# A fused two-FFN and attention block on eight cores: new instruction orders and PSUM banks, late waits first, weights loaded three rows a partition, epsilon in the squaring, six of eight key masks on GpSimd, the last tile in three pieces

### What does this kernel compute?

```python
def ffn(x):                       # weights 352x128, 352x128, 128x352
    gate = fp4_linear(x, w_gate)  # fp4_linear: blocks of 16 along the last axis of x and w are
    y = fp4_linear(x, w_up)       # scaled by max|.|/6, rounded to the grid 0 .5 1 1.5 2 3 4 6,
    h = silu(gate) * y            # scaled back, then multiplied
    return fp4_linear(h, w_down)

def attention(x):                 # 512 tokens, 16 query heads, 4 key/value heads of 8
    q, k, v = split(x @ w_qkv)
    q, k = rope(l2_norm(q)), rope(l2_norm(k))
    scores = where(causal, q @ k.T / sqrt(8), -1e30)
    return (softmax(scores) @ v) @ w_o

x = x + 0.5 * ffn(layernorm(x))   # x: 8 sequences of 512x128, one per core
x = x + attention(layernorm(x))
x = x + 0.5 * ffn(layernorm(x))   # layernorm: (x - mean) / sqrt(var + 1e-5)
```

### What was edited?

- Every engine's list is in a new order, and the table of PSUM banks is new. Within an operation the wait that is expected last now stands first.
- The gate and up weights are loaded as 118 partitions of three adjacent rows each (352 rows and a repeat of the last), where each partition had three rows that lay 128 apart; the copy out of PSUM after the transposes puts the columns back in order. The first tile of x is now issued from ScalarE's queue, ahead of the up weights.
- Epsilon is no longer added to the variance by an instruction (`var_x`, `var_a`): the square's bias is sqrt(1e-5/128), and the centred values of a row sum to nought, so the accumulated sum of squares holds the epsilon.
- The mask of the diagonal steps 1, 2 and 3 is no longer added on TensorE; GpSimd sets the hidden probabilities to 0 after the exp (`hide_later`, six instructions of 128x1024), and the products with the values wait for that. Step 0 stays on TensorE.
- The last tile of the second FFN goes in pieces of 128, 128 and 96 hidden columns, where it had 256 and 96.
- Several operations change engine (the letters of the signals: V DVE, A ACT, G POOL, P PE).

```diff
--- before.py
+++ after.py
+    WP = -(-FF // FC)
...
-    PIECES = [(0, 0, 352), (1, 0, 352), (2, 0, 352), (3, 0, 352), (4, 0, 352), (5, 0, 352), (6, 0, 352), (7, 0, 256), (7, 256, 96)]
+    PIECES = [(0, 0, 352), (1, 0, 352), (2, 0, 352), (3, 0, 352), (4, 0, 352), (5, 0, 352), (6, 0, 352), (7, 0, 128), (7, 128, 128), (7, 256, 96)]
...
-    SCORE_BANK = (6, 0, 6, 2, 6, 4, 6, 0, 4, 6, 0, 4, 0, 4, 6, 4, 6, 0, 4, 6)
...
+    SCORE_BANK = (4, 6, 2, 0, 4, 2, 6, 4, 6, 2, 6, 0, 2, 6, 0, 6, 2, 0, 2, 0)
...
-        s_wdiv = Signal("w_divided", "VGG")
+        s_wdiv = Signal("w_divided", "GGG")
...
-        s_xdeq = Signal("x_quantised", "G" * 8)
...
+        s_xdeq = Signal("x_quantised", "GGGGVGGG")
...
-        s_hdiv = Signal("h_divided", "GGGVGGGVG")
...
+        s_hdiv = Signal("h_divided", "GGGGGGGVVG")
...
-        s_hdeq = Signal("h_quantised", "GGGVGGGVV")
...
+        s_hdeq = Signal("h_quantised", "GVVGGGGGVV")
...
-        s_var = Signal("x_variance", "GGGVVGVV")
-        s_xrs = Signal("x_scale_back", "V" * 8)
+        s_xrs = Signal("x_scale_back", "GGGGVVVG")
...
-        s_rot = Signal("rotated", "VVGV")
-        s_kn = Signal("k_normed", "VGVV")
-        s_qn = Signal("q_normed", "VVVV")
...
+        s_rot = Signal("rotated", "GVGV")
+        s_kn = Signal("k_normed", "VVGV")
+        s_qn = Signal("q_normed", "GVGG")
...
-        s_klo = Signal("k_low", "VVVG")
-        s_qlo = Signal("q_low", "VVGV")
...
+        s_klo = Signal("k_low", "GVVV")
+        s_qlo = Signal("q_low", "VVVG")
...
-        s_kTe = Signal("kT_evacuated", "VAVV")
+        s_kTe = Signal("kT_evacuated", "AVVV")
...
-        s_sel = Signal("keys_hidden", "P" * 8)
+        s_sel = Signal("keys_hidden", "PPGGGGGG")
...
+        weight = lambda buf, n, w: cols(buf, n, w)[0:(WP, WP, P)[n]]
...
+        last_rows = lambda buf, n: cols(buf, n, FP)[WP - 1:WP].rearrange("p (c k) -> p c k", c=FC)
+        last_row = lambda w: w[FF - 1:FF, :].unsqueeze(1).to_broadcast([1, FC, P])
+        by_chunk = lambda ap, n: ap if n == 2 else ap.rearrange("k (c p) -> k c p", p=P)[:, :, 0:WP]
...
-            sp.dma_start(wraw[:, 0:FP - P].rearrange("p (c k) -> p c k", k=P),
-                         w_gate[0:FP - P, :].rearrange("(c p) k -> p c k", p=P)).then_inc(l_gate, 16)
-            sp.dma_start(xd[:, 0, :], xv[:, 0, :]).then_inc(l_x0, 16)
+            sp.dma_start(wraw[0:WP - 1, 0:FP], w_gate[0:whole, :].rearrange("(p c) k -> p (c k)", c=FC)).then_inc(l_gate, 16)
+            sp.dma_start(last_rows(wraw, 0), last_row(w_gate)).then_inc(l_gate, 16)
...
-                pool.memset(eps[:, :], NORM_EPS).then_inc(eps_made, 1)
+                pool.memset(eps_root[:, :], (NORM_EPS / D) ** 0.5).then_inc(eps_made, 1)
...
-            def var_x(u):
+            def root_x(u):
                 pool.wait_ge(*s_sqv.done(u))
-                pool.tensor_tensor(vareps[:, u:u + 1], var[:, u:u + 1], eps[:, 0:1], ALU.add).then_inc(s_var.of(u), 1)
-            def root_x(u):
-                pool.wait_ge(*s_var.done(u))
+                if u == 0:
+                    pool.wait_ge(half_made, 1)
                 pool.tensor_tensor(rstd[:, u:u + 1], vareps[:, u:u + 1], half[:, 0:1], ALU.pow).then_inc(s_rstd.of(u), 1)
+            def back_x(u):
+                pool.wait_ge(*s_rstd.done(u))
+                pool.wait_ge(*s_xscale.done(u))
+                pool.tensor_tensor(cols(xscale_r, u, XB), cols(xscale, u, XB), rstd[:, u:u + 1].to_broadcast([P, XB]),
...
+            def norm_q(t):
+                pool.wait_ge(*s_rot.done(t))
+                pool.wait_ge(*s_rinv.done(t))
+                pool.tensor_tensor(heads(cols(qn, t, H * HD)), heads(cols(rot, t, HK * HD))[:, 0:H, :],
+                                   spread(cols(rinv, t, HK)[:, 0:H], HD), ALU.mult).then_inc(s_qn.of(t), 1)
...
+            def hide_later(n):
+                t, pair = n // 2, n % 2
+                m = STEPS.index((t, t))
+                pool.wait_ge(*s_exp.done(2 * m + pair))
+                chunk = cols(probs, m % RING * 2 + pair, PAIR * J * P).rearrange("p (h q) -> p h q", q=P)
+                pool.affine_select(out=chunk, in_=chunk, compare_op=ALU.is_ge, fill=0.0, base=0,
+                                   pattern=[[0, PAIR * J], [1, P]], channel_multiplier=-1).then_inc(s_sel.of(n), 1)
+            identity(); attention_constants(); divide_blocks(qw, 0); root_x(0); divide_blocks(qw, 1); back_x(0)
+            dequantise(qw, 0); dequantise(qx, 0); root_x(1); dequantise(qw, 1); back_x(1); root_x(2); root_x(3)
+            dequantise(qx, 1); back_x(2); divide_blocks(qw, 2); dequantise(qx, 2); back_x(3); dequantise(qx, 3)
+            divide_blocks(qh, 0); dequantise(qw, 2); dequantise(qh, 0); divide_blocks(qh, 1); divide_blocks(qh, 2)
+            divide_blocks(qh, 3); root_a(0); rope_cos(0); rope_sin(0); rotate(0); dequantise(qh, 3); rope_cos(1)
+            root_a(1); norm_q(0); rope_sin(1); low_k(0); root_a(2); rope_sin(2); rope_cos(2); root_a(3); rotate(2)
+            norm_q(2); norm_k(2); rope_sin(3); hide_later(2); hide_later(3); rope_cos(3); norm_q(3); hide_later(4)
+            low_q(3); hide_later(5); root_x(4); hide_later(6); hide_later(7); root_x(5); root_x(6)
+            dequantise(qx, 5); dequantise(qx, 6); divide_blocks(qh, 4); root_x(7); back_x(7); divide_blocks(qh, 5)
+            dequantise(qx, 7); dequantise(qh, 4); divide_blocks(qh, 6); dequantise(qh, 5); dequantise(qh, 6)
+            divide_blocks(qh, 9); dequantise(qh, 7)
         @block.scalar
...
-                act.dma_start(wraw[0:LAST, FP - P:FP], w_gate[FP - P:FF, :]).then_inc(l_gate, 16)
-                act.dma_start(wraw[:, FP:2 * FP - P].rearrange("p (c k) -> p c k", k=P),
-                              w_up[0:FP - P, :].rearrange("(c p) k -> p c k", p=P)).then_inc(l_up, 16)
-                act.dma_start(wraw[0:LAST, 2 * FP - P:2 * FP], w_up[FP - P:FF, :]).then_inc(l_up, 16)
+                whole = FC * (WP - 1)
+                act.dma_start(x[:, 0:D], x_in[0:P, :]).then_inc(l_x0, 16)
+                act.dma_start(wraw[0:WP - 1, FP:2 * FP],
+                              w_up[0:whole, :].rearrange("(p c) k -> p (c k)", c=FC)).then_inc(l_up, 16)
+                act.dma_start(last_rows(wraw, 1), last_row(w_up)).then_inc(l_up, 16)
...
-                act.activation(cols(wT, n, FP), bank(W_BANK[n], FP), ACT.Copy,
+                act.activation(by_row(cols(wT, n, FP), n), by_chunk(bank(W_BANK[n], FP), n), ACT.Copy,
...
-                act.activation(cols(square, u, D), bank(XC_BANK[u], D), ACT.Square, scale=float(D) ** -0.5,
-                               accum_out=var[:, u:u + 1]).then_inc(s_sqv.of(u), 1)
+                if u == 0:
+                    act.wait_ge(eps_made, 1)
+                act.activation(cols(square, u % NT, D), bank(XC_BANK[u], D), ACT.Square, bias=eps_root[:, 0:1],
+                               scale=float(D) ** -0.5, accum_out=vareps[:, u:u + 1]).then_inc(s_sqv.of(u), 1)
...
-                dve.memset(wraw[LAST:P, FP - P:FP], 0.0).then_inc(w_padded, 1)
-                dve.memset(wraw[LAST:P, 2 * FP - P:2 * FP], 0.0).then_inc(w_padded, 1)
...
+                rows = (WP, WP, P)[n]
                 pe.wait_ge(*s_wdeq.done(n))
+                free(emptied)
                 for c in range(FC):
-                    ins = pe.transpose(bank(W_BANK[n])[:, c * P:(c + 1) * P], cols(wq, n * FC + c, P), ident[:, :])
+                    ins = pe.transpose(bank(W_BANK[n])[:, c * P:c * P + rows], cols(wq, n * FC + c, P)[0:rows],
+                                       ident[0:rows, 0:rows])
                 ins.then_inc(s_wT.of(n), 1)
...
             def weigh(m, *emptied):
                 t, kt = STEPS[m]
+                for n in (2 * m + 1, 2 * m):
+                    pe.wait_ge(*(s_sel.done(2 * t + n % 2) if kt == t and s_sel.homes[2 * t] == "G" else s_exp.done(n)))
                 free(emptied)
                 if m == FIRST_STEP[t]:
                     pe.wait_ge(*s_v.done(t))
-                for n in (2 * m, 2 * m + 1):
-                    pe.wait_ge(*(s_sel.done(2 * t + n % 2) if kt == t and s_sel.homes[2 * t] == "G" else s_exp.done(n)))
...
+            pe.wait_ge(ident_made, 1); keep_clock(4, 0); transpose_x0(0); keep_clock(1, 1); centre_x0(0)
+            keep_clock(5, 0); transpose_x0(1); transpose_x0(2, s_sqv.done(0), s_xdiv.done(0)); centre_x0(1)
+            centre_wqkv(s_wcode.done(0)); centre_x0(2, s_xcode.done(0)); transpose_x0(3); transpose_x(0)
+            transpose_w(0); centre_x0(3, s_wcode.done(1)); keep_clock(1, 7); transpose_w(1, s_xdiv.done(2)); gate(0)
+            up(0); transpose_x(1); keep_clock(1, 3); gate(1, s_xcode.done(2)); transpose_x(2, s_hid.done(0)); up(1)
+            transpose_x(3, s_silu.done(1)); gate(2); gate(3); up(2, s_wqe.done(0)); up(3, s_silu.done(2))
+            transpose_w(2, s_hcode.done(0)); transpose_h(0, s_hid.done(2)); residual(0, s_hid.done(3))
```

(79 more changed lines are left out.)

245 lines of the change are left out of this document (101 added, 144 removed).

### What does the profiler show before the change?

The page is one execution under the profiler, slowest core; times in us unless marked ns, Lnnn a source line. Parts: engine busy times, 40 slices in busy tenths (PEclk is TensorE's granted clock), DMA queues, the critical chain, the costliest instruction groups (busy, mean ns, idle before and its releaser), DMA issues.

```text
span 79.3 us, 1459 instructions; the slowest of 8 cores (78.6 to 79.3 us)
## 1 busy us (share of the span) xinstructions
PE 67.6 (85%) x419; PEld 41.9 (53%) x419; DVE 59.1 (75%) x237; ACT 51.8 (65%) x129; POOL 33.0 (42%) x75
## 2 busy tenths in 40 slices
PE   0999388678878899689999999999999999399980
PEld 0997263345466787334233375421424667299960
DVE  2206999999999999999695478753225799999830
ACT  0701757665966377789996997997993447355530
POOL 6400789558656945459301000450000408684100
PEclk9999999999999999999999999999999999999999
DMA  0875000000000000000000000000000000000121
GB/s 11 236 105 152 0 0 0 0 4 0 0 0 0 12 0 4 0 0 0 0 0 4 8 0 0 0 0 0 0 0 0 0 0 0 0 8 0 33 66 33
DMA packets 2471, 1.34 MB, mean 17 GB/s; under 512 B 352, under 2 KB 2464, under 8 KB 2464
## 3 DMA queue, kind: packets, MB, share of 16 engines
q1 hardware_dynamic: 1968, 1.03, 5.4%
q10 hardware_dynamic: 496, 0.23, 1.0%
HBM read 1.00 MB, written 0.26 MB: 16 GB/s over the span
## 4 chain that ended last, share of the span: by engine, by line
PE 47%; DVE 34%; DMA 6%; issue 4%; ACT 2%; POOL 2%; ACTq 1%; DVEq 0%; POOLq 0%
PE psum L929 11%; DMA wraw<-in_L_ffn_w_up 6%; PE psum L917 5%; PE psum L871 5%; PE psum L825 4%; PE psum L834 4%; DVE h L618 3%; PE psum L937 3%; PE psum L891 2%; PE psum L843 2%; PE psum L903 2%; DVE hmax L529 2%; DVE xscale_r L612 2%; DVE ht L550 2%; PE psum L811 2%
## 5 line engine op out<-in xcount | busy, mean ns | idle before, releaser
L491 ACT ACTIVATE probs<-psum 128x1024 f32<-128x1024 f32 x20 | 19.4, 1023 | 1.3 <-PE psum L917 1.2
L773 PE MATMUL psum<-ident 128*128 128x128 f32 x56 | 10.3, 324 | 1.8 <-POOL ident L296 1.8
L327 POOL TENSOR_TENSOR rstd<-vareps,half 128x1 f32<-128x1 f32 x8 | 4.4, 550 | 15.1 <-DVE vareps L606 15.1
L929 PE MATMUL psum<-probs,v_sb 128*32 128x512 f32 x80 | 10.4, 603 | 0.0
L773 PEld LDWEIGHTS psum<-ident 128*128 128x128 f32 x56 | 9.3, 239 | 2.0 <-POOL ident L296 1.8
L917 PE MATMUL psum<-qT,kT 32*128 32x512 f32 x40 | 7.1, 494 | 0.1
L834 PE MATMUL psum<-wT,xT 128*128 128x352 f32 (+2 forms) x18 | 6.6, 446 | 0.7 <-ACT wT L410 0.5
L312 POOL TENSOR_TENSOR ha<-h,hinv 128x352 f32<-128x352 f32 (+1 forms) x7 | 5.1, 723 | 4.1 <-DVE hinv L539 4.1
L917 PEld LDWEIGHTS psum<-qT,kT 32*128 32x128 f32 x40 | 2.7, 181 | 7.6 <-issue 4.1
L825 PE MATMUL psum<-wT,xT 128*128 128x352 f32 (+2 forms) x18 | 6.2, 443 | 0.1
L406 ACT ACTIVATE psum<-ha 128x352 f32<-128x352 f32 (+2 forms) x9 | 3.9, 433 | 2.8 <-POOL ha L312 1.0
(11 more groups left out here) (138 smaller groups left out, 168.8 us busy)
## 6 DMA issues: line engine op xcount, KB each, us to landing
out<-x_out SPq DMA_DIRECT2D x4, 64.0 KB, 1.6
x<-x_in SPq DMA_DIRECT2D x1, 192.0 KB, 5.5
wraw<-in_L_ffn_w_down SPq DMA_DIRECT2D x1, 176.0 KB, 5.4
wraw<-in_L_ffn_w_gate SPq DMA_DIRECT2D x1, 128.0 KB, 2.7
wraw<-in_L_ffn_w_up ACTq DMA_DIRECT2D x1, 128.0 KB, 2.8
wqkv_sb<-in_L_attn_w_qkv SPq DMA_DIRECT2D x1, 96.0 KB, 5.2
x<-x_in SPq DMA_DIRECT2D x1, 64.0 KB, 2.4
wo_sb<-in_L_attn_w_o SPq DMA_DIRECT2D x1, 64.0 KB, 4.7
```

What stands on the lines that cost most here:

```text
L327: pool.tensor_tensor(rstd[:, u:u + 1], vareps[:, u:u + 1], half[:, 0:1], ALU.pow).then_inc(s_rstd.of(u), 1)
L491: act.activation(probs[:, at:at + PAIR * J * P], psum[:, first:first + PAIR * 512], ACT.Exp, scale=ATT_SCALE).then_inc(s_exp.of(n), 1)
L773: pe.matmul(bank(place, P), ident[:, :], ident[:, :], start=True, stop=True)
L929: ins = pe.matmul(bank(PV_BANK[t])[g * ROWS:(g + 1) * ROWS, :], cols(v_sb, kt * G + g, ROWS), group_probs(m, g), start=m == FIRST_STEP[t], ...
```

### How fast was the old version?

| what | value |
|---|---|
| time, median of 3 runs | 81.36 us (81.22 to 81.43) |
| the profiled execution's own time | 81.14 us |
| its span, slowest core / all cores | 79.3 us / 78.6 to 79.3 us |
| TensorE (PE) busy, weight loads (PEld) busy | 67.6 us (85%), 41.9 us (53%) |
| VectorE (DVE) busy | 59.1 us (75%) |
| ScalarE (ACT) busy | 51.8 us (65%) |
| GpSimd (POOL) busy | 33.0 us (42%) |
| granted TensorE clock, all cores | 1.0 of full speed |

### What happened to the run time?

New time over old: 0.9726, so faster.

| what | before | after |
|---|---|---|
| time, median (lowest to highest) | 81.29 us (81.02 to 81.43) | 79.14 us (78.93 to 79.61), 4 runs each |
| ratio, 95% interval | | 0.9726 (0.969 to 0.9762): 2.2 us less |
| the profiled execution's own time | 81.14 us | 79.61 us |
| its spans, all cores | 78.6 to 79.3 us | 75.8 to 77.9 us |

The kernel is faster by 2.7%, inside the predicted range. Ratios here compare undisturbed runs alone, so one can differ from the quotient of two medians (most in the second experiment, where two runs of four, 77.50 and 78.56 us, are left).

A forecast was written before the change was run, and what follows sets the result against it. Limits in turn: the wait for the up weights, VectorE to the projection's end, TensorE in the attention with ScalarE close behind. 0.7 + 1.3 + 1.2 + 0.2 = 3.4 us off 81.36 gave 78.0, taken as 78.5, range 76.6 to 80.4.

The forecast's parts named there:

- The start gives 0.7 us: Start: three rows in one piece shorten the load, and gate maximum, scale and inverse go ahead of the up weights; 0.7 us.
- VectorE's stage gives 1.3 us that reach the end: From the start to the projection's end: about 2 us net of work leaves VectorE, of which about 1.3 us reaches the end.
- The attention gives 1.2 us, with ScalarE as its new limit: Attention: twelve mask products leave TensorE, perhaps 2.6 us; ScalarE's slack was 1.6 us, so about 1.2 us is kept.
- Masks of up to 2.1 us in GpSimd's list could make it slower: Masks ahead of other GpSimd work delay scores and exps, and slower GpSimd steps sit on the first FFN: 82.3 us; slower 0.08.
- The last tile's pieces, 0.2 us: End of the second FFN: finer pieces of the last tile give 0.2 us.
- 0.5 for waits that would not fit: Whole kernel: the sum gave 78.0 us, but 78.5 was taken since some of the new order's waits will not fit.

The follow-up runs named there:

- the second experiment: The changed kernel with the copy of x1's fourth tile and the low part of the first q put earlier in VectorE's list: 78.71 us, ratio 0.9591.

### Why was the prediction right in its total and wrong in several steps?

The forecast was 78.5 us in a range of 76.6 to 80.4, with a chance of 0.88 for faster; the kernel takes 79.14 us where it took 81.29.

**The main cause** is that six of eight key masks left TensorE, in lists and banks that were arranged for it. With those masks alone put back on TensorE the changed kernel takes 82.37 us, 3.2 us more and above the kernel before: ScalarE then waits 3.6 us for scores, and its last exp comes 3.1 us later at the same first exp. Not all of this is the products' own price. From first to last exp it is then 24.3 us, where the kernel before, with the same masks on TensorE, takes 22.3, so about 2 us of it is that the new lists take these masks badly. Neither half stands alone: the masks on GpSimd in the old lists take 83.86 us, a loss of 2.5 us. So the gain of 2.2 us can't be split into a share of the masks and one of the lists. New lists made for masks on TensorE weren't run, and without them it is not shown that the masks had to move: the earlier start (1.3 us at the first hidden tile) and the shorter way from the last exp to the end (20.6 us, was 21.9) are there with the masks back on TensorE too.

**"The start gives 0.7 us."** Under-sized, and half of its reason failed: the first hidden tile came 1.3 us earlier on core 0, but not by a shorter load. The gate weights' maximum is taken later than before (4.46 us, was 3.51). What comes earlier is the inverse of their scales, at 5.26 us instead of 6.61, since it no longer stands behind the maximum of the up weights. With the old layout in the new lists the first hidden tile comes as early (13.7 us on the middle core in both), and yet the kernel takes 80.16 us, 1.0 us more: in each of its four runs the slowest core has a granted clock of 0.954 to 0.957, lower than any core of the changed kernel. On one such core VectorE waits 1.28 us for the up weights, and TensorE then stands at 0.50 from 10 to 12 us.

**"VectorE's stage gives 1.3 us that reach the end."** This step failed: it expected 2 us of work to leave VectorE. At the first copy of x1T (the transposed rows behind the first FFN) another 1.3 us had been gained, 2.6 in all, but at the first exp 0.5 was left, so from the first hidden tile to the first exp 0.8 us were lost where 1.3 were to be gained. Between 20 and 32 us VectorE does 45 instructions instead of 52 and is still busy 11.47 us, where it was 11.71: only 0.24 us left it. Work that went to GpSimd holds the rest. An instruction of 0.17 us takes 0.71 beside a GpSimd multiplication of 0.79 and ends with it, and eight such instructions take 2.2 us more than elsewhere (0.6 in the kernel before). This is read from the traces; no run has put these operations back on VectorE. The step's count was off as well: eight additions of epsilon leave VectorE, not seven, and only five of them are in this stage, while of the three copies that leave it two come back for another tile.

The order of what stays matters too. The copy of the fourth tile's x1T, and the low part of the first tile's queries, stood in VectorE's list some 2 us after their inputs. With both put forward in the list, the copy came 2.0 us earlier and the first scores 1.1, but the first exp only 0.4: in ScalarE's list it stands behind operations on the second tile's queries, which waited 0.84 us for VectorE.

**"The attention gives 1.2 us, with ScalarE as its new limit."** This held: first to last exp fell from 22.3 to 21.2 us, 1.1, and TensorE was level with ScalarE (15.21 and 15.06 of 16 us busy). What the forecast left out is that TensorE had 1.1 us less left over between the last exp and the second FFN. That stays with the masks back on TensorE (2.5 us in both), so it comes from the lists.

**"Masks of up to 2.1 us in GpSimd's list could make it slower."** A mask takes 1.09 us, half of the bound, and didn't hold GpSimd's list. The way to the slower side exists all the same, by another mechanism: in the old lists the masks held VectorE. Its two-input instructions on 20 elements took 1.06 us instead of 0.17 beside a mask, and 0.38 beside masks cut in four. In the changed kernel one is held beside a mask too (0.55 us for the same one at 39.34 on core 0), but the copies out of PSUM that stand ahead of it run beside the masks unhindered.

The Trainium skill has this in "SBUF — State Buffer", section "Who interferes with whom": VectorE and GpSimd share a pair of ports as an exclusive lock, and a VectorE instruction with two inputs in SBUF contends with a GpSimd instruction that reads SBUF, while one with at most one such input, outside its two-port modes, does not. The traces agree: 1.06 us beside masks of 1.1 to 1.2, 0.38 beside pieces of about 0.4, and no hold of a copy from PSUM (0.68 us for 512 columns beside a mask, 0.69 without).

**Left out of the forecast: the granted clock.** After waits of 1.16 and 0.81 us TensorE stood at half its clock, 0.50, for two microseconds and more, on three of eight cores in the profiled run and on five or six in the others. Such a core ends about 1 us later. With 14 unread products in the hole every core kept its clock, and the kernel took 78.68 us: 0.5 us were lost there. The Trainium skill says in "TensorE: Matmul & The Clock Gate", section "Part 1: The HAM clock gate", that the clock has two levels, 1.2 GHz for an idle engine and 2.4 GHz for a busy one. The rows show both levels, but idle time alone doesn't decide which: 0.50 behind the two waits on three cores, 1.00 on the five others, of which core 0 had waited 1.15 and 0.80 us in the same places.

**The last tile's pieces, 0.2 us.** From TensorE's first product of the second FFN behind the exps to the end, 18.3 us became 18.1. That is the size forecast, but no run isolates the pieces. The order of waits gave nothing: with the old order of the waits in the new lists the kernel took 79.06 us.

**How the total came out.** On a core at full clock 1.3 + 1.3 - 2.1 + 1.1 + 1.1 + about 0.2 makes 2.9 us; cores that lose the clock take the kernel's gain down to 2.2. The forecast's 3.4 us, less 0.5 for waits that would not fit, was 2.9 too, but by other terms: it had 0.6 us too little at the start, 1.0 too little from the first exp to the second FFN, and 2.1 too much in VectorE's stage. That these made up for one another is luck.

**Open:** which parts of the new lists carry the gain, what epsilon in the square's bias is worth, and how the 2.5 us of the masks alone divide. There, with the masks on GpSimd in the old lists, cores that kept the clock needed 0.8 to 0.9 us more from first to last exp and those with 0.958 needed 2.4 to 2.7 more, but 20 unread products that kept the clock everywhere gave 84.00 us: the 12 ahead of the first masked products lasted 2.84 us and covered a wait of 1.67. Putting the products with the values behind the scores, to free TensorE, gave 85.22 us, with 2.59 us of waiting for VectorE's copy of the keys instead.

### What carries over to other kernels?

Work taken off the limiting engine counts only as far as the lists let it, and as far as the engine that takes it doesn't hold the one that gave it: look up how long the instructions that stay take beside the ones that moved, and, for each consumer behind it, whether its input's copy stands in the list where it now becomes ready. A move of an operation and the new order made for it should be tried together and apart, as here one loses 2.5 us without the other. When work goes to GpSimd, list what VectorE does at the same time: copies from PSUM can stand there, but short instructions with two SBUF inputs on the critical chain are held.

### What did the runs show of the hardware?

- A GpSimd select of 128x1024 in f32 takes 1.09 us, of 128x256 0.40 us: four quarters of a pair of masks take 3.17 us, the pair in whole 2.39.
- A VectorE instruction of 0.17 us takes 1.06 us beside such a select, 0.38 beside a quarter, and another of 0.17 us takes 0.71 beside a GpSimd multiplication of 128x352 that takes 0.79 us.
- Two waits of TensorE, 1.16 and 0.81 us, with 0.33 us of work between, stood ahead of a granted clock of 0.50 on three of eight cores, and core 0 kept 1.00 behind waits as long; 14 unread products in the same place kept 1.00 on all.
- Cores of one run differ by more than 1 us in when the same weights land (gate weights' maximum at 4.46 us on core 0 and 5.68 on core 4). With three adjacent rows a partition that maximum starts at 4.26 to 5.68 us, with three rows 128 apart, in the same lists, at 3.78 to 4.38.
